# Sorted experts with up products two blocks ahead, the next layer's first queries inside their last blocks, and attention outputs moved to the value bank

### What does this kernel compute?

```python
x = x + jnp.tanh(g_xattn[0]) * _L0_xattn_ref(_layernorm(x, axis=-1), ctx_1024, ctx_1024, ...)
x = x + jnp.tanh(g_ffn[0]) * _L0_ffn_ref(_layernorm(x, axis=-1), ...)      # 8 experts, 2 per token, and a shared one
x = x + jnp.tanh(g_xattn[1]) * _L1_xattn_ref(_layernorm(x, axis=-1), ctx_1024, mask_BxS2_if1, ...)
...
# one attention
scores = jnp.einsum('bhqd,bhkd->bhqk', q, k) / jnp.sqrt(jnp.float32(D_K))
attn = jax.nn.softmax(scores, axis=-1)
out = jnp.einsum('bhqk,bhkd->bhqd', attn, v)
return jnp.einsum('bsd,ed->bse', out, Wo) + bo
...
# the experts of layer 0
top_scores, top_idx = jax.lax.top_k(scores, K)                             # K = 2 of E = 8
up = jnp.einsum('th,ehi->tei', xf, up_w) + up_b
hact = jax.nn.gelu(up, approximate=False)
eo = jnp.einsum('tei,eih->teh', hact, down_w) + down_b
combined = jnp.einsum('teh,te->th', eo * 0.1, w)
out = (shared + combined)
out = out / (jnp.max(jnp.abs(out), axis=-1, keepdims=True) + 1e-06)
```

### Which lines change?

- `UP_LEAD = 2`: TensorE issues the up product of block j + 2 ahead of the down product of block j; the transposes of a sorted group come four blocks ahead, not three.
- The first two chunks' sums, update, statistics and normalised rows move into the loop of VectorE, at blocks 35 to 44; the first chunk's transposes and queries follow the down products of blocks 39 and 41. The second chunk's transposes and queries stay behind the last block.
- SyncE puts the first chunk's queries ahead of the last group's store, and stacks all four first batches of layer 1 itself; GpSimd no longer stacks two of them between the third and the fourth gather.
- The two transfers that zero the sorted rows become sixteen, each issued by GpSimd behind one expert's weight part.
- OT and Y move from bank 7 to the value bank of the other parity, `bank[4 + (b + 1) % 2]`. NT no longer waits for x_done, OT for the copy of the next batch's values in place of x_done and nm_lo; the values of batch b wait for x_done of batch b - 3. VectorE's low half of the maxima comes one step later.

```diff
...
 RING = 3
-LEAD = 3
+LEAD = 4
+UP_LEAD = 2
 BIAS_AT = (4, 9, 14, 19)
...
 FIRST = (1, 3)
+FIRSTS = (0, 2, 3)
 NEAR = (2, 3)
...
     return 4 if L in NEAR else 0
+
+
+def firsts(L):
+
+    return sum(layer <= L for layer in FIRSTS)
...
     per_layer = len(range(slot, NB, SLOTS))
-    return 80 * (L * per_layer + b // SLOTS + 1) - 64 * (L + 1) * (slot in FIRST)
+    return 80 * (L * per_layer + b // SLOTS + 1) - 64 * firsts(L) * (slot in FIRST)
...
                     store_group(q)
+                    if q == len(GROUPS) - 2:
+                        put_queries(1, 0)
...
                     sorted_rows()
-                put_queries(L, 0)
+                else:
+                    put_queries(L, 0)
                 wait_written(query_job(L, 0))
                 sp.wait_ge(zeroed, 1)
-                for b in (0, 2):
+                for b in (0, 2) if L in FIRSTS else range(BC):
                     stack_queries(sp, L, b, stack_in[b % SLOTS])
...
                     pool.dma_start(dst, src).then_inc(mask_rows, 16)
-            for rows in xsort:
-                zeros = a["q_const"][1:2, :].to_broadcast((BLOCKS * P * P * 2 // (NG * CT), NG * CT))
-                pool.dma_start(rows.rearrange("r d -> (r d)").bitcast(F16).rearrange("(o t) -> o t", t=NG * CT), zeros
-                               ).then_inc(scr_rest, 16)
...
                     pool.tensor_tensor(lo[:, e, :], raw[:, e, :], hi[:, e, :], ALU.subtract).then_inc(moe_lo, 1)
+                    if 2 * e + i < 2 * 8:
+                        h, part = divmod(2 * e + i, 8)
+                        n = BLOCKS * P // 8
+                        rows = xsort[h][n * part:n * (part + 1)].rearrange("r d -> (r d)").bitcast(F16)
+                        zeros = a["q_const"][1:2, :].to_broadcast((n * P * 2 // (NG * CT), NG * CT))
+                        pool.dma_start(rows.rearrange("(o t) -> o t", t=NG * CT), zeros).then_inc(scr_rest, 16)
...
-            pool.wait_ge(scr_rest, 64)
+            pool.wait_ge(scr_rest, 32 + 16 * 16)
             pool.wait_ge(xn_ready[1], NB)
...
             gather(2)
-            first_stacks(1)
             gather(3)
...
                     pe.wait_ge(stack_in[slot], stacked(L, b))
-                    if b in FIRST:
-                        pe.wait_ge(first_in[b // 2], 64 * (L + 1))
+                    if b in FIRST and L in FIRSTS:
+                        pe.wait_ge(first_in[b // 2], 64 * firsts(L))
                 if n >= 2:
...
                         pe.wait_ge(oc_cp, batches0 + b - 1)
+                    if j == 0 and b >= 3:
+                        pe.wait_ge(x_done, batches0 + b - 2)
                     for g in range(NG):
...
                         pe.wait_ge(ot_cp, batches0 + b + 1)
-                        pe.matmul(bank[7][:, 2 * P:3 * P], OT[:, b % 2, :], WO[:, L, :], start=True, stop=True
+                        pe.matmul(bank[4 + (b + 1) % 2][:, 0:P], OT[:, b % 2, :], WO[:, L, :], start=True, stop=True
                                   ).then_inc(y_done, 1)
...
                         pe.wait_ge(max_done, units0 + b * 4 + 4)
-                        if b >= 4 + wait // 4:
-                            pe.wait_ge(x_done, batches0 + b - 3 - wait // 4)
+                        if b >= 1:
+                            pe.wait_ge(nm_lo, batches0 + b)
                         if L in NEAR:
...
                         pe.wait_ge(on_done, batches0 + b + 1)
-                        pe.wait_ge(nm_lo, batches0 + min(b + 4 + wait // 4, NB))
-                        if b >= 1:
-                            pe.wait_ge(x_done, batches0 + b)
-                        pe.transpose(bank[7][:, P:2 * P], ON[:, b % 2, :], ID[:]).then_inc(ot_done, 1)
+                        pe.wait_ge(oc_cp, batches0 + min(b + 2, NB))
+                        pe.transpose(bank[4 + (b + 1) % 2][:, P:2 * P], ON[:, b % 2, :], ID[:]).then_inc(ot_done, 1)
                     c = chunk_at(OWN_V, n)
...
                 sorted_transposes(0)
-                e = {0: sorted_up(0)}
+                e = {j: sorted_up(j) for j in range(UP_LEAD)}
                 for j in range(2 * BLOCKS):
...
                         sorted_transposes(q)
-                    if j + 1 < 2 * BLOCKS:
-                        e[j + 1] = sorted_up(j + 1)
+                    if j + UP_LEAD < 2 * BLOCKS:
+                        e[j + UP_LEAD] = sorted_up(j + UP_LEAD)
                     sorted_down(j, e.pop(j))
...
                         routed_bias(BIAS_AT.index(j - 2))
-                for c in range(2):
-                    transposes(1, c, bank[6])
-                    if c == 0:
+                    if j == 39:
+                        transposes(1, 0, bank[6])
+                    if j == 41:
                         pe.wait_ge(bias_add, NC)
-                    else:
-                        pe.wait_ge(p_sum, query_job(1, 0) + 1)
-                    queries(1, c, bank[7])
+                        queries(1, 0, bank[7])
+                transposes(1, 1, bank[6])
+                pe.wait_ge(p_sum, query_job(1, 0) + 1)
+                queries(1, 1, bank[7])
...
                             act.wait_ge(y_done, batches0 + b - 1)
-                        act.copy(OT[:, b % 2, :], bank[7][:, P:2 * P]).then_inc(ot_cp, 1)
+                        act.copy(OT[:, b % 2, :], bank[4 + (b + 1) % 2][:, P:2 * P]).then_inc(ot_cp, 1)
                     c = chunk_at(T_STEPS[L], n - 1)
...
                         sorted_out(q - 1)
+                    if j == 40:
+                        hi_part(2, 0, bank[6])
+                    if j == 42:
+                        query_sums(1, 0, bank[7])
                 sorted_out(len(GROUPS) - 1)
-                for c in range(2):
-                    hi_part(2, c, bank[6])
-                    query_sums(1, c, bank[7])
+                hi_part(2, 1, bank[6])
+                query_sums(1, 1, bank[7])
...
                 for n in range(STEPS + wait):
-                    b = due(n, L_LAG)
+                    b = due(n, L_LAG + 1)
                     if b is not None:
...
                             dve.wait_ge(xb_done, NC * L + b // BC + 1)
-                        dve.scalar_tensor_tensor(out=X[:, b, :], in0=bank[7][:, 2 * P:3 * P], scalar=TG[:, L:L + 1],
+                        dve.scalar_tensor_tensor(out=X[:, b, :], in0=bank[4 + (b + 1) % 2][:, 0:P], scalar=TG[:, L:L + 1],
                                                  in1=X[:, b, :], op0=ALU.mult, op1=ALU.add).then_inc(x_done, 1)
...
                         add_bias(BIAS_AT.index(j - 3))
-                for c in range(2):
-                    gathered(c)
-                    expert_update(c)
-                    chunk_stats(c)
-                    inverse_root(MV, slice(BC * c, BC * (c + 1)))
-                    for b in range(BC * c, BC * (c + 1)):
-                        normed(1, b)
-                    lo_part(2, c, bank[6])
-                    query_lo(1, c)
+                    for c, at in ((0, (35, 36, 37, 38)), (1, (39, 41, 43, 44))):
+                        if j == at[0]:
+                            gathered(c)
+                        if j == at[1]:
+                            expert_update(c)
+                        if j == at[2]:
+                            chunk_stats(c)
+                        if j == at[3]:
+                            inverse_root(MV, slice(BC * c, BC * (c + 1)))
+                            for b in range(BC * c, BC * (c + 1)):
+                                normed(1, b)
+                    if j == 40:
+                        lo_part(2, 0, bank[6])
+                    if j == 42:
+                        query_lo(1, 0)
+                lo_part(2, 1, bank[6])
+                query_lo(1, 1)
...

```

### What did one profiled run look like?

The page is one execution under the profiler, slowest core; times in us unless marked ns, Lnnn a source line. Parts: engine busy times, 40 slices in busy tenths (PEclk is TensorE's granted clock), DMA queues, the critical chain, the costliest instruction groups (busy, mean ns, idle before and its releaser), DMA issues. The chain is left out here.

```text
span 888.5 us, 21716 instructions
## 1 busy us (share of the span) xinstructions
PE 635.8 (72%) x7951; PEld 485.7 (55%) x7951; DVE 627.2 (71%) x1646; ACT 452.3 (51%) x895; POOL 306.2 (34%) x390
## 2 busy tenths in 40 slices
PE   0586899638888878436697987799996705588882
PEld 0364677326666655225576765588883204356661
DVE  5895876684454444569888656876758998778977
ACT  2353687534555555213464654266564743156671
POOL 4650085067100330360166745232320200243333
PEclk9997999769899999759898999999999956779995
DMA  6499330113111220131432011133301000213201
GB/s 233 138 286 235 101 87 3 24 34 99 37 28 43 64 75 25 39 94 33 129 95 81 14 24 40 34 81 87 75 11 24 1 0 1 71 48 72 52 9 49
DMA packets 105688, 59.40 MB, mean 67 GB/s; under 512 B 74249, under 2 KB 100786, under 8 KB 105202
## 3 DMA queue, kind: packets, MB, share of 16 engines
q1 hardware_dynamic: 96034, 44.25, 17.8%
q0 software_dynamic: 9552, 13.76, 5.7%
HBM read 38.92 MB, written 24.78 MB: 72 GB/s over the span
## 5 line engine op out<-in xcount | busy, mean ns | idle before, releaser
L1488 ACT ACTIVATE PR<-bank 128x512 f32<-128x512 f32 x256 | 151.6, 594 | 133.5 <-PE bank L946 78.3
L1915 DVE TENSOR_REDUCE NM<-bank 128x4 f32<-128x512 f32 x256 | 172.5, 677 | 32.2 <-PE bank L873 30.6
L873 PE MATMUL bank<-SK,SQ 128*128 128x128 f16 x1024 | 115.4, 229 | 34.5 <-DVE NM L1915 18.7
L944 PE MATMUL bank<-SQ,SK 128*128 128x128 f16 x1024 | 134.0, 222 | 0.2 <-ACT PR L1488 0.2
L814 PE MATMUL bank<-REGION 128*128 128x128 f16 (+1 forms) x432 | 98.2, 234 | 44.6 <-DVE REGION L162 21.3
L873 PEld LDWEIGHTS bank<-SK,SQ 128*128 128x128 f16 x1024 | 83.4, 104 | 58.3 <-DVE NM L1915 21.5
L775 POOL DMA_DIRECT2D SQ<-NMR x128 | 69.8, 548 | 128.4 <-DVE NMR L162 118.3
L1554 ACT ACTIVATE REGION<-bank,BT 128x128 f32<-128x128 f32 x184 | 69.3, 456 | 54.2 <-PE bank L816 54.2
L815 PE MATMUL bank<-REGION 128*128 128x128 f16 (+1 forms) x432 | 96.8, 231 | 0.0
L816 PE MATMUL bank<-REGION 128*128 128x128 f16 (+1 forms) x432 | 96.6, 231 | 0.0
L944 PEld LDWEIGHTS bank<-SQ,SK 128*128 128x128 f16 x1024 | 94.2, 100 | 1.7 <-issue 1.0
(11 more groups left out here) (363 smaller groups left out, 1526.8 us busy)
## 6 DMA issues: line engine op xcount, KB each, us to landing
SK<-kscr SPq DMA_DIRECT2D x64, 128.0 KB, 2.6
SQ<-qscr SPq DMA_DIRECT2D x224, 32.0 KB, 2.3
kscr<-PJH SPq DMA_DIRECT2D x32, 128.0 KB, 2.4
qscr<-PJH SPq DMA_DIRECT2D x32, 128.0 KB, 2.1
xsort<-q_const_in POOLq DMA_DIRECT2D x2, 1472.0 KB, 14.9
REGION<-xsort SPq DMA_DIRECT2D x10, 256.0 KB, 3.7
ysort<-REGION SPq DMA_DIRECT2D x10, 256.0 KB, 2.4
REGION<-up_w_in SPq DMA_DIRECT2D x3, 768.0 KB, 6.7
```

Source lines behind the costliest of these rows:

```text
L873: mm = pe.matmul(dst[:, cols], SQ[:, slot, j, cols], SK[:, slot, cols], start=L != 2, stop=True)
L944: mm = pe.matmul(dst[:, cols], SK[:, slot, cols], SQ[:, slot, j, cols], start=L != 2, stop=L in NEAR)
L1488: act.activation(PR[:, m % 4, :], bank[2 + m % 2][:], ACT.Exp, scale=float(DK) ** -0.5).then_inc(exp_done, 1)
L1915: ins = dve.tensor_reduce(to, bank[n % 2][:].rearrange("p (g t) -> p g t", g=NG), AX.X, ALU.max, negate=True)
```

### What were the times without the change?

| | |
|---|---|
| median of three | 891.47 us |
| the profiled execution: time, span | 890.19 us, 888.5 us |
| busy in the span: PE, DVE, ACT, POOL | 635.8, 627.2, 452.3, 306.2 us |
| mean granted clock of TensorE | 0.899 |

### What was predicted before the run?

Where the change acts most, the prediction took a handover as the bound, TensorE waiting mostly for VectorE before the next attention. Sum: 891.5 - 23 + 3 - 6 - 12 - 2 = 851.5, about 852 us, between 836 and 870.

### Did it help?

The kernel now needs 3.1% less time.

| | before | after |
|---|---|---|
| median | 890.94 us (4 runs, 890.07 to 891.88) | 862.72 us (4 runs, 861.55 to 864.70) |
| ratio, 95% interval | | 0.9685, 0.9663 to 0.9708 |
| the profiled execution: time, span | 890.19 us, 888.5 us | 864.70 us, 863.0 us |
| busy PE, DVE, ACT, POOL | 635.8, 627.2, 452.3, 306.2 us | 637.4, 634.0, 445.1, 310.2 us |
| mean granted clock | 0.899 | 0.902 |

What follows compares the result with a forecast made beforehand.

Steps and rivals of the forecast that it cites:

- the handover: From the last sorted block to the next attention's scores: 28.7 us shrinks to 5.6 us, taking away 23 us.
- the work moved into the blocks: VectorE's chunk work, moved largely into blocks where VectorE idles more than half: charged 3 us.
- the zeroing: Zeroing of sorted rows, coinciding with a stall at 70 to 80 us: spread over the expert weights, returns 6 us.
- the outputs' bank: In attention, moving two of bank 7's three users frees TensorE's waits; a third of 35 us counted: 12 us.
- the lead: Up products two blocks ahead: the wait taken for the expert number's register load stays, only jitter goes, 2 us.
- the values' wait for X: Slower case, value bank: new x_done wait costs 0.3 us in each of 64 batches (19 us); chance of slower 0.03.

### Why the prediction held in its main term and counted ten microseconds too many

The prediction was 852 us, between 836 and 870; 862.7 us was measured. Its sum was 23 us from the handover less 3 us for the work moved into the blocks, 6 from the zeroing, 12 from the outputs' bank and 2 from the lead.

The time lies in the range, but the range is 34 us wide: the main term held, and two of the smaller ones did not.

**The handover carries the gain, as predicted.** Before, TensorE mostly waited in the 28.7 us between the last down product and the first scores of attention 1, while VectorE worked through the first two chunks one after the other. After, the gap is 5.3 us, and the prediction had 5.6, taken from what remains of the second chunk's chain. With the chunk work put back behind the last block alone, the kernel took 877.2 us: 14.4 of the 28.2 us are lost again. That is less than the 20 us by which the stage between the last gelu and attention 1 shortened, because the work is not free inside the blocks: they take 139.7 us with it and 135.5 without. It is also less than the 20 us that the prediction counted net (23 less 3).

**The charge for the moved work and the lead were both too small, and that they cancel is luck.** The prediction charged 3 us for the chunk work and credited the lead (up products two blocks ahead) with 2. Without chunk work in them the blocks take 5.9 us less than before the change (141.4 to 135.5 us), where of the whole change only the lead acts on them. The chunk work then costs 4.1 us in the blocks and 3.5 behind the last gelu (the last down product ends 6.1 us after it, not 2.6). Net that is 1.7 us slower; the prediction had 1 us slower. With the lead undone in the changed kernel, it took 865.5 us, 2.8 more, with an interval that overlaps: beside the chunk work the lead is worth little. The prediction put the lead's small gain down to a register load ahead of each up product, which stays. This row of the kernel before shows it on TensorE's queue, once in each of the 46 blocks (least, median and longest ns):

```profile
L1169 PEldq TENSOR_LOAD <-ETAB x46: 295/303/603, 216.0 to 358.9; - x46
```

It stayed at some 0.30 us, and the weight loads' wait for "issue" at the first product line fell only from 45.4 to 43.3 us. But 46 such loads are 14 us, a third of that wait; what the rest of it is, no run shows.

**The outputs' bank is the step that failed: 12 us were counted, 2.3 came.** The prediction read two waits of TensorE, 24.8 us at the transposed output and 9.9 at the transposed maxima, and took a third of them as gain, since moving two of the three users out of bank 7 frees them. The 24.8 us are a row of the weight loads that ended in "issue" (time in which an engine waits for nothing that the profile shows), and not a wait for the bank; they fell to 14.2. The waits of the products themselves for X were 9.9 + 9.2 + 8.1 = 27.2 us, of which the prediction had the first alone. The other two rows of the kernel before (transposed output; transposed maxima of the last two layers):

```profile
PE bank L1024 <- DVE X L1945: 9.2, 8, 2.8
...
PE bank L1015 <- DVE X L1945: 8.1, 9, 1.6
```

The change did free these, but the value bank has users too, and 29.3 us of waits came in their place: 18.3 of the shifted scores for the low half of the maxima, which now comes a step later, and 11.0 of the values for X (the scores' wait for the maxima fell, and smaller waits rose). With the outputs put back into bank 7 the kernel took 865.0 us, and its trace has TensorE idle for 226.5 us of the span, against 225.6 in the changed kernel: nearly all of the waits were traded and not removed. With the low half alone put back a step it took 862.4, and TensorE's wait for the low half became VectorE's for the high half. That a ring of engines makes the pace, and that the move changed only the place at which each waits for the next, fits these rows but no run shows it directly. The mistake was to price waits by the rows that would vanish, without pricing the waits that the change itself adds; the prediction named the values' wait for X as a risk, but not the low half's.

**The zeroing was sized well in its stall and badly in its sum: 6 us were counted, 2.3 came.** The prediction expected 6 us from spreading two large transfers over the expert weights. The stall did vanish: units 16 to 32 of attention 0 take 26.9 us and not 35.4. But with the zeroing put back to its early place the kernel took only 2.3 us more, 865.0, for the sixteen transfers are issued by GpSimd between the expert weights, 0.6 us each. GpSimd's work on the weights, begun 4.8 us earlier, ended at 150 us as before, and its end now ran beside VectorE's root of twelve batches (one over the standard deviation of the rows), which took 5.5 us in place of 1.7, with X and attention 0's last values behind it. With the transfers issued behind the last weights the root took 1.8 us and the kernel 856.8 us: well placed, the zeroing is worth 8 us and not 2. The prediction counted the transfers' bytes against the DMA engines, and not their issue against GpSimd's own time.

These two terms were counted 13.4 us too high, more than the 10.7 us by which the forecast missed; the parts are not additive, since the four undone one at a time give 14.4 + 2.3 + 2.3 + 2.8 = 21.8 of the 28.2 us. The three small ones have intervals that overlap that of the changed kernel; that each of them is above zero is not shown.

### What carries over to other kernels?

A serial chain between two stages, in which one engine works and the others wait, can be moved into the stage before, where that engine has idle time (here VectorE was busy 13.9 of 31 us); price it by what the moved work takes from that stage, here 7.6 us of the 23 that the gap lost. A wait that comes from a shared buffer is worth only what the path is shortened: list the waits that the new place adds beside those that it frees, in rows of one kind (products with products, not with weight loads), and expect little where both sums agree. Before many small transfers replace a large one, look at the engine that issues them: the issues take time in its own stream, and what that stream works on ends later, beside other work.

### What did the runs show of the hardware?

Small VectorE operations on 12 elements for each partition, 0.11 to 0.17 us alone, took up to 1.04 us beside GpSimd's operations of 1.16 us, and ended together with them. The Trainium skill, "SBUF — State Buffer", says in the section "Who interferes with whom" that a VectorE instruction with two SBUF inputs contends with a GpSimd instruction that reads SBUF, and in the section "Summary: rules for kernel authors" that the second of the two to issue is blocked until the first has finished. The trace agrees: two operations of the root after the change that have two SBUF inputs took 1.01 us each and ended at 148.13 and 150.04 us, and the GpSimd operations beside them, which read SBUF and had started first, ended at 148.10 and 150.02. The root's first operation, with one input, was held too, 1.04 us in place of 0.11; the sentence on two inputs does not cover it.

TensorE's granted clock, read in windows, was 0.76 between 333 and 364 us after the change and 1.00 before, among blocks of the same products: TensorE worked 21.7 of these 31 us after and 23.8 before, with longer pauses while VectorE, 27.0 us busy in place of 13.9, did the chunks. With the chunk work put back behind the blocks it was 1.00 from the first gelu of block 35 to the last gelu; in the changed kernel it was 0.86 there. Single products lasted 0.31 us where it was at its lower level, 1.2 GHz (0.50 between 360 and 365 us), and 0.23 at 2.4. How much of the 7.6 us that the moved work costs is this clock, and how much VectorE's delay, was not separated. The window after the change, and then the one before (length, busy us of PE, PEld, DVE, ACT, POOL; clock, DMA share, GB/s):

```profile
333.00:364.00 31.00, 21.67 (x203) 17.15 (x203) 27.01 (x88) 14.76 (x38) 0.00 (x0) 0.76 0.10 31
```

```profile
333.00:364.00 31.00, 23.76 (x240) 16.87 (x239) 13.94 (x25) 17.58 (x45) 0.00 (x0) 1.00 0.09 27
```
